# A graph layer and an ODE layer in one kernel: prologue reordered, last Z summed by message chunks, Picard's side work moved ahead of y0

## Chip, cores and metric

The kernel runs on one core of a Trainium2 chip. The metric is device time in microseconds (us), the median of several runs. The engines are called TensorE (PE in the profile), VectorE (DVE), ScalarE (ACT), GpSimd (POOL) and SyncE (SP); SyncE only issues DMAs here, GpSimd issues gathers and scatters and does some elementwise work.

## What is computed

With N = 10000 nodes of D = 512 features, E = 5000 edges with 64 attributes, H = 32:

```python
xn = layernorm(x)
h = mish(concat(xn[src], xn[dst], edge_attr) @ W1 + b1)
messages = mish(h @ W2 + b2)
agg = segment_sum(messages, dst, N)
u = mish(concat(xn, agg) @ W3 + b3)
y = xn + u @ W4 + b4
x = x + layernorm(y) * gamma + beta
z = layernorm(x)                      # rows of z are 10000 times of an ODE
x = x + rk4(y0 = z[0])                # f(y) = W3 tanh(W2 tanh(W1 y + b1) + b2) + b3, one step per row
```

The ODE part needs z of row 0 only (y0), so that one row is computed first, by itself.

## The kernel before

Everything is in f32. A product of two f32 matrices is made in three passes: each operand is split in a high part (ScalarE copies it to a rounded type) and a low part (VectorE subtracts the high part), and the products high×high, high×low and low×high are added in PSUM. PSUM has eight banks, `banks[0]` to `banks[7]`. Each engine has its own list of instructions, written out by hand in the order in which they stand in the kernel (one function per engine: `sync`, `gpsimd`, `scalar`, `vector`, `tensor`), and waits on named semaphores. An engine does its list in order: a wait holds all that stands behind it.

Stages:

- **Prologue.** W1 (two pieces, of the source and target half), its attribute rows with b1, W2 and W3's lower half are loaded by SyncE in five pieces into two staging buffers (`tmp` and `zsum`, used in turn) and split by `edge_weights(n)` and `attr_weights()` on ScalarE and VectorE. A piece is loaded when the low part of the one before it in its buffer is done (`split_lo`). GpSimd gathers the rows of x for block 0, eight gathers of 125 rows (four source, four target), then those of block 1. SyncE also loads the "smalls" (b3, b2, gamma, beta, b4, L454), and fills the table `message_sums` in DRAM with b3 in 20 pieces of 1 MB.
- **Edge blocks.** NE = 10 blocks of 500 edges. Per block: `rows_stats` and `rows_norm` (layer norm of gathered rows), nine `group`s of transposes (four source tiles, four target tiles, attributes) that are copied out as `fTh`, `fTl`, `layer1` (four chunks of 26 matmuls), `layer2` (four chunks of 12). mish takes ScalarE four passes (Exp, Square, Ln, Exp) and VectorE one or two per chunk; the message of a chunk is split into `msgh`, `msgl`. In the window after the next block's layer 1 come the messages times W3 (`messages`, Z of a tile of 125 edges), the split of Z (`z_high`, `z_low`), the sum of edges with the same target inside the tile (`combine`, a product with a 0/1 matrix), `sums_out` (to `zsum`) and a scatter-add of GpSimd (`scatter`; each waits for the one before).
- **Turn.** Block 9 has no next block. After its layer 2 TensorE makes the ODE's small matrices (L1821, L1825), the node 0 row times W3 as 32 one-column products (L1831), then for each of four tiles `messages` and `combine`. Row 0's sum (`row0_add`) is turned to columns (L1811), goes through mish, times W4 (L1847), and through two layer norms to y0. In the order around it, VectorE takes the statistics of the first node tile set and the small matrices between the Z tiles.
- **Picard.** Nine steps find the ODE's path at 16 nodes (`picard`, each: product, Tanh, product, Tanh, product, V copied). The first four steps also hold, on TensorE, ScalarE and VectorE, the transposes and splits of the first four node tiles (`turn_tile`, `x_high`, `x_low`), and the first one the product with `y0b3_wide`.
- **ODE stages** (20 chunks of 500 times and a scan) and **nodes** (20 sets of 500 rows), which follow.

x of the first node set is loaded (SyncE, L563) into memory that holds the staged W3 of the node layer, so that load waits for the 32 one-column products (`row_steps` 8).

```python
            sp.wait_ge(s["row_steps"], 8)
            sp.wait_ge(s["n_lo"], 1)
            for h in range(2):
                x_load(0, 0, h)
```

Of the kernel before, what the change touches and what calls it, by code (L numbers as in the profile page):

```python
# [5 lines left out]
def gnn_ffn_kernel(  # L6
# [81 lines left out]
    with ctx:  # L88
# [272 lines left out]
        STAGE_LAG = 2  # L361
        SUM_LAG = 3
# [73 lines left out]
        def _(sp):  # L436
# [15 lines left out]
            for to, of in (  # L452
                (b3_bc[:, :], row(b3).to_broadcast([128, D])),
                (b2_col[:, :], b2.rearrange("(k p) -> p k", p=128)),  # L454
                (gamma_bc[:, :], row(gamma).to_broadcast([P, D])),
                (beta_bc[:, :], row(beta).to_broadcast([P, D])),
                (b4_bc[:, :], row(b4).to_broadcast([P, D])),
            ):
                sp.dma_start(to, of, allow_slow_non_contiguous=True).then_inc(s["smalls_in"], 16)
# [8 lines left out]
            piece_load(4)  # L468
            sp.wait_ge(s["o_set"], 5)
# [329 lines left out]
        def _(act):  # L799
# [37 lines left out]
            def z_high(i, q, first=False):  # L837
# [4 lines left out]
                nc.scalar.activation(zh[:, q % 2, :], banks[4 + q % 2][0:P, :], ACT.Copy).then_inc(s["z_hi"], 1)  # L842

            def sums_out(i, q, first=False):
# [4 lines left out]
                nc.scalar.activation(zsum[0:P + 1, q, :], banks[4 + q % 2][0:P + 1, :], ACT.Copy).then_inc(s["c_out"], 1)  # L849
# [123 lines left out]
            z_high(NE - 1, 0)  # L973
            act.wait_ge(s["xv_done"], S)
            nc.scalar.activation(shift[:, :, 0], mv[:, :, 0, 1], ACT.Ln, bias=eps_col[0:P, :]).then_inc(s["pre_ln"], 1)
            act.wait_ge(s["pre_ln"], 1)
            nc.scalar.activation(rstd[:, :, 0], shift[:, :, 0], ACT.Exp, scale=-0.5).then_inc(s["pre_ln"], 1)
            for q in range(1, S):
                z_high(NE - 1, q)
                sums_out(NE - 1, q - 1)  # L980
            sums_out(NE - 1, S - 1)
# [11 lines left out]
            nc.scalar.activation(b3_parts(1).bitcast(f32r), b3_parts(0), ACT.Copy).then_inc(s["rhs_hi"], 1)  # L993
            row_guess(21, 1)
# [14 lines left out]
            def x_high(c, w, count):  # L1009
                act.wait_ge(s["xt_up"], count)  # L1010
                nc.scalar.activation(xTh[c][:, :, w * P:(w + 1) * P], turned_of(4), ACT.Copy).then_inc(s["xt_hi"], 1)  # L1011
# [109 lines left out]
        def _(dve):  # L1121
# [199 lines left out]
            def z_low(i, q):  # L1321
                dve.wait_ge(s["z_hi"], S * i + q + 1)
                nc.vector.tensor_tensor(zl[:, q % 2, :], banks[4 + q % 2][0:P, :], zh[:, q % 2, :].bitcast(f32),
                                        ALU.subtract).then_inc(s["z_lo"], 1)

            for part in range(S):
                rows_stats(0, part)
# [4 lines left out]
            for g in range(NT):  # L1332
                group(0, g, first=True)
                if g == 1:
                    edge_weights(0)
            edge_weights(1)
            dve.wait_ge(s["bias_rows"], 2)
            attr_weights()
# [748 lines left out]
```

## Time and profile before

| what | before |
|---|---|
| median of 3 runs | 1248.39 us (1248.01 to 1249.44) |
| profiled execution | 1249.74 us, span 1248.0 |
| TensorE matmul busy | 1139.3 us, 91% |
| VectorE, ScalarE, GpSimd busy | 66%, 68%, 50% |
| chain that ended last | PE 85%, ACT 4%, DVE 4%, POOL 3%, DMA 2% |

The profile is of one execution. Times are from the span's start. The chain of waits is followed back from the last instruction: at each step to what released it. "x8" is a count of instructions, Lnn a line of the kernel before.

### The profile page before, as it was taken

The page shows a single profiled execution, that of the slowest core. Times are in us where ns is not written, and L with a number is a line of the kernel's source. Part 1 is how long each engine was busy: PE and PEld are TensorE (multiplying, and loading weights), DVE is VectorE, ACT ScalarE, POOL GpSimd, SP SyncE. Part 2 cuts the span into 40 slices and gives each one's busy share as a digit, 9 for nine tenths or more (in the row PEclk, how much of TensorE's full clock was granted, in tenths as well). Part 3 has the DMA queues.
Part 4 walks back from the last instruction along what each step waited for, and adds up shares of the span by engine and source line. Part 5 has one row for each costly group of instructions (what it writes and reads, how often), then busy time and mean ns, then how long its engine had stood idle before and what let it go on. Part 6 is the DMA issues. An engine that isn't in the chain of part 4 may idle for free.

```text
span 1248.0 us, 18868 instructions
## 1 busy us (share of the span) xinstructions
PE 1139.3 (91%) x5343; PEld 911.7 (73%) x5343; DVE 818.5 (66%) x1640; ACT 852.5 (68%) x1376; POOL 621.1 (50%) x743
## 2 busy tenths in 40 slices
PE   0569999999999999999569899999999999999994
PEld 0458888888888888877234578888888888888872
DVE  2556677576675766556536677777777777777763
ACT  0567677686776867655327688787877887787861
POOL 4421415324143241212100458777877877787777
PEclk9779999999999999998659999999999999999998
DMA  6599614234142341143530355556666465665433
GB/s 176 176 331 314 179 32 94 58 69 97 29 95 57 70 96 27 25 116 58 100 74 1 110 138 160 139 156 170 171 173 158 138 179 155 187 168 139 129 108 97
DMA packets 85821, 154.42 MB, mean 124 GB/s; under 512 B 45505, under 2 KB 48775, under 8 KB 78018
## 3 DMA queue, kind: packets, MB, share of 16 engines
q1 hardware_dynamic: 51214, 122.96, 35.1%
q0 software_dynamic: 34560, 30.90, 12.3%
q8 instruction: 21, 0.34, 0.1%
q14 instruction: 26, 0.21, 0.1%
HBM read 100.68 MB, written 52.97 MB: 123 GB/s over the span
## 4 chain that ended last, share of the span: by engine, by line
PE 85%; ACT 4%; DVE 4%; POOL 3%; DMA 2%; issue 2%; SPq 0%; POOLq 0%; DVEq 0%; ACTq 0%
PE bank L1699 34%; PE bank L1966 17%; PE bank L1741 17%; PE bank L1703 6%; PE bank L1962 3%; PE bank L2018 1%; PE bank L1917 1%; PE bank L1908 1%; DMA rows<-in_x_dram,dst_cur 1%; PE bank L1767 1%; POOL yb L778 1%; POOL rows L692 1%; PE bank L1768 1%; POOL ob L783 1%; DMA tmp<-in_L_gnn_W_dram 1%
## 5 line engine op out<-in xcount | busy, mean ns | idle before, releaser
L702 POOL DMA_INDIRECT message_sums<-zsum,sum_row_i x36 | 73.6, 2045 | 204.2 <-DMA message_sums<-zsum,sum_row_i 152.0
L1741 PE MATMUL bank<-fTh,W1h 128*128 128x500 f32 x360 | 140.6, 391 | 12.9 <-DVE W1l L1136 12.9
L1699 PE MATMUL bank<-W4h,uTh 128*125 128x512 f32 x320 | 132.2, 413 | 0.0
L1966 PE MATMUL bank<-xTh,W3ah 128*128 128x500 f32 x320 | 130.6, 408 | 0.0
L794 POOL TENSOR_TENSOR xnb<-xraw,b_bc 125x512 f32<-125x512 f32 x80 | 103.8, 1298 | 52.1 <-DVE Pex L1543 52.1
L1699 PE MATMUL bank<-W4h,uTl 128*125 128x512 f32 x320 | 126.2, 394 | 0.0
L1699 PE MATMUL bank<-W4l,uTh 128*125 128x512 f32 x320 | 126.1, 394 | 0.0
L1741 PE MATMUL bank<-fTh,W1l 128*128 128x500 f32 x320 | 125.5, 392 | 0.0
L1741 PE MATMUL bank<-fTl,W1h 128*128 128x500 f32 x320 | 125.3, 392 | 0.0
L1966 PE MATMUL bank<-xTh,W3al 128*128 128x500 f32 x320 | 125.1, 391 | 0.0
L1966 PE MATMUL bank<-xTl,W3ah 128*128 128x500 f32 x320 | 124.4, 389 | 0.0
L1078 ACT ACTIVATE mish<-bank 128x500 f32<-128x500 f32 x80 | 47.1, 588 | 95.3 <-PE bank L1966 95.3
L1500 DVE TENSOR_TENSOR xTl<-bank,xTh 128x500 fp32r<-128x500 f32 x80 | 54.3, 679 | 82.7 <-ACT xTh L1011 82.6
L783 POOL TENSOR_TENSOR ob<-ob,yb 125x512 f32<-125x512 f32 x80 | 103.4, 1293 | 7.9 <-POOL yb L778 2.0
L778 POOL TENSOR_TENSOR yb<-yb,gamma_bc 125x512 f32<-125x512 f32 x80 | 104.0, 1300 | 0.0
L1646 DVE SCALAR_TENSOR_TENSOR u<-mish,bank 128x500 f32<-128x500 f32 x80 | 54.0, 675 | 67.2 <-ACT mish L1090 67.2
L1741 PEld LDWEIGHTS bank<-fTh,W1h 128*128 128x128 f32 x360 | 68.6, 190 | 27.1 <-issue 13.1
L1703 PE MATMUL bank<-ident,rows 125*128 125x125 f32 x320 | 45.4, 292 | 42.1 <-ACT rows L834 36.6
L1197 DVE SCALAR_TENSOR_TENSOR tmp<-tmp,bank 128x500 f32<-128x500 f32 x40 | 27.0, 675 | 75.4 <-ACT tmp L870 75.4
L1106 ACT ACTIVATE yb<-yb,shift,rstd 125x512 f32<-125x512 f32 x80 | 64.2, 802 | 17.1 <-POOL shift L772 17.1
L1703 PEld LDWEIGHTS bank<-ident,rows 125*128 125x128 f32 x320 | 40.4, 153 | 48.3 <-issue 38.0
L681 POOL COPY src_cur<-src_all 125x4 int32 (+1 forms) x10 | 1.9, 189 | 145.7 <-PE bank L1703 145.7
(285 smaller groups left out, 3258.8 us busy)
## 6 DMA issues: line engine op xcount, KB each, us to landing
message_sums<-b_bc SPq DMA_DIRECT2D x20, 1024.0 KB, 10.3
xraw<-in_x_dram SPq DMA_DIRECT2D x40, 448.0 KB
agg<-message_sums SPq DMA_DIRECT2D x20, 896.0 KB
ob<-in_x_dram SPq DMA_DIRECT2D x20, 896.0 KB
out_dram<-ob SPq DMA_DIRECT2D x20, 896.0 KB
steps_in<-sums_by_time SPq DMA_DIRECT2D x60, 62.5 KB
attr<-in_edge_attr_dram SPq DMA_DIRECT2D x20, 125.0 KB
drow_i<-in_dst_dram SPq DMA_DIRECT2D x10, 244.1 KB
```

Source lines behind the costliest of these rows:

```text
L702: nc.gpsimd.indirect_dma_start(message_sums[:, :], bass.IndirectOffsetOnAxis(ap=(sum_row_last if last else sum_row_i)[:, q:q + 1], axis=0) ...
L778: nc.gpsimd.tensor_tensor(yb[:, w, :], yb[:, w, :], gamma_bc[:, :], ALU.mult).then_inc(s["yg_done"], 1)
L783: nc.gpsimd.tensor_tensor(ob[:, c, w, :], ob[:, c, w, :], yb[:, w, :], ALU.add).then_inc(s["yx_done"], 1)
L794: nc.gpsimd.tensor_tensor(xnb[:, c, w, :], xraw[:, c, w, :], b4_bc[:, :], ALU.add).then_inc(s["xnb_done"], 1)
L1078: nc.scalar.activation(mish[:, k, :], banks[q][:, 0:R], ACT.Exp).then_inc(s["ne_done"], 1)
L1106: nc.scalar.activation(yb[:, w, :], yb[:, w, :], ACT.Identity, bias=shift[:, f, 1:2], scale=rstd[:, f, 1:2]).then_inc(s["yn_done"], 1)
L1500: nc.vector.tensor_tensor(xTl[c][:, :, cols], turned_of(4), xTh[c][:, :, cols].bitcast(f32), ALU.subtract).then_inc(s["xt_lo"], 1)
L1646: nc.vector.scalar_tensor_tensor(u[:, k, :], mish[:, k, :], 1.0, banks[q][:, 0:R], ALU.subtract, ALU.mult, reverse0=True).then_inc(s["u_do ...
L1699: op = nc.tensor.matmul(to, l, r, start=(m == 0), stop=(m == len(passes) - 1))
L1703: op = nc.tensor.transpose(to, of, ident[0:P, 0:P])
L1741: op = nc.tensor.matmul(banks[m][:, 0:R], l, r, start=(n == 0), stop=(n == len(passes) - 1))
L1966: op = nc.tensor.matmul(banks[m][:, 0:R], l, r, start=False, stop=(n == len(passes) - 1))
```

## The change

It has three parts. On SyncE, the smalls are loaded after the fifth weight piece and no longer before the first wait. On ScalarE and VectorE the splits of W1 and of the attribute rows come before the layer norm of block 0. In the turn, TensorE sums the four Z tiles of block 9 chunk by chunk of the message into four banks (`LAST`), with the one-column products (`row_part`) around the four `combine`s; x's statistics come behind row 0's mish on VectorE. The small matrices and the transposes of the first four node tiles (into banks 4 to 7, `TURNED`) come behind the product with W4 on TensorE, that is while VectorE makes y0; three low parts (`parts_low`) move from ahead of y0 into the first Picard step.

ScalarE at the program's start; `e_lnv`, `e_rstd` and `rows` are block 0's layer norm, `fTh` the groups. Before:

```order
L822 ACTIVATE e_lnv<-e_mv,eps_col 125x8
L824 ACTIVATE e_rstd<-e_lnv 125x8
L834 ACTIVATE rows<-rows,e_shift,e_rstd 125x512 x4
L801 ACTIVATE W1h<-tmp 128x2048
L828 ACTIVATE fTh<-bank 128x4x125 x4
L801 ACTIVATE W1h<-zsum 128x2048
L828 ACTIVATE fTh<-bank 128x4x125 x4
L828 ACTIVATE fTh<-bank 128x500
L801 ACTIVATE W1h<-tmp 128x512
L801 ACTIVATE W1l<-tmp 64x512
...
L801 ACTIVATE W2h<-zsum 128x2048
```

And now:

```order
L803 ACTIVATE W1h<-tmp 128x2048
L803 ACTIVATE W1h<-zsum 128x2048
L803 ACTIVATE W1h<-tmp 128x512
L803 ACTIVATE W1l<-tmp 64x512
L803 ACTIVATE W1l<-tmp 1x512 x2
L824 ACTIVATE e_lnv<-e_mv,eps_col 125x8
L826 ACTIVATE e_rstd<-e_lnv 125x8
L836 ACTIVATE rows<-rows,e_shift,e_rstd 125x512 x4
L830 ACTIVATE fTh<-bank 128x4x125 x8
L830 ACTIVATE fTh<-bank 128x500
L803 ACTIVATE W2h<-zsum 128x2048
```

All of W1 now stands ahead of the layer norm, and no split between the groups. VectorE's list is changed alike.

TensorE after block 9's layer 2; in brackets the semaphores that an instruction waits for. Before:

```order
L1821 MATMUL bank<-fW1T,fW 128x128 [waits o_mats_in]
...
L1825 MATMUL bank<-fb,fW1T 128x1 [waits o_consts_in]
...
L1831 MATMUL bank<-row_cols,node_staging 128x1 [waits n_staged,row_steps]
L1831 MATMUL bank<-row_cols,node_staging 128x1 x15
L1699 MATMUL bank<-W3h,msgh 125x512 [waits c_out,lo_done]
...
L1699 MATMUL bank<-W3h,msgh 125x512 [waits c_out]
...
L1767 MATMUL bank<-zh,same 126x512 [waits same_made,z_lo]
```

And now:

```order
L1835 MATMUL bank<-W3h,msgh 125x512 [waits c_out,lo_done]
...
L1835 MATMUL bank<-W3h,msgh 125x512 [waits m_done]
...
L1835 MATMUL bank<-W3h,msgh 125x512 [waits lo_done]
...
L1844 MATMUL bank<-row_cols,node_staging 128x1 [waits n_staged,row_steps]
L1844 MATMUL bank<-row_cols,node_staging 128x1 x7
L1774 MATMUL bank<-zh,same 126x512 [waits same_made,z_lo]
...
L1844 MATMUL bank<-row_cols,node_staging 128x1 x8
L1818 MATMUL bank<-ident,b_bc 128x1 [waits row_steps,row0_sum]
```

Z no longer waits for the copies of the tile before (`c_out` with each tile) but only for the low part of a chunk (`lo_done`) and for free banks; the products on the staged weights are halved around the combines.

VectorE between row 0's mish and `row_y`, the first layer norm of the row. Before:

```order
L1447 TENSOR_TENSOR row_cols<-row_cols 128x4 [waits row_sides,row_steps]
L1449 MEMSET zeros 128x500
L1450 MEMSET Pex 128x1
L1451 MEMSET y0b_wide 128x512
L1453 TENSOR_TENSOR steps_rhs<-steps_in,steps_rhs 32x512 [waits rhs_hi]
L1455 TENSOR_TENSOR b_rows<-b_rows 1x512
L1458 COPY y0b_wide<-fb 128x16 [waits y0_wide]
L1461 TENSOR_TENSOR row_y<-bank,row_norm_b 1x512 [waits row_steps]
```

And now:

```order
L1428 TENSOR_TENSOR row_cols<-row_cols 128x4 [waits row_sides,row_steps]
L1433 BN_STATS stats<-xraw 125x6 [waits x_in]
...
L1433 BN_STATS stats<-xraw 125x6 [waits x_in1]
...
L1436 BN_AGGR mv<-stats 125x2 [waits xs_done]
...
L1437 COPY y0b<-fb 128x4
L1438 MEMSET zeros 128x500
...
L1440 MEMSET y0b_wide 128x512
L1443 COPY y0b_wide<-fb 128x16 [waits y0_wide]
L1148 TENSOR_SCALAR var_eps<-mv 125x4 [waits pre_ln]
...
L1447 SCALAR_TENSOR_TENSOR shift<-mv,rstd 125x4 [waits pre_newton]
L1450 TENSOR_TENSOR row_y<-bank,row_norm_b 1x512 [waits row_steps]
```

x's statistics, aggregates and Newton step, which stood among the Z tiles, now stand directly ahead of `row_y`; two low parts have left this place.

The diff, cut to its core:

```diff
+        LAST = (4, 5, 0, 1)
+        TURNED = (4, 5, 6, 7)
@@ sync
             attr_load(0, 1)
-            for to, of in (
-                (b3_bc[:, :], row(b3).to_broadcast([128, D])),
...
-                sp.dma_start(to, of, allow_slow_non_contiguous=True).then_inc(s["smalls_in"], 16)
             sp.wait_ge(s["split_lo"], PIECE_LO[0])
...
             piece_load(4)
+            for to, of in (
+                (b3_bc[:, :], row(b3).to_broadcast([128, D])),
...
+                sp.dma_start(to, of, allow_slow_non_contiguous=True).then_inc(s["smalls_in"], 16)
@@ scalar
+            edge_weights(0)
+            edge_weights(1)
+            attr_weights()
             rows_rstd(0)
             rows_norm(0, 0)
             rows_norm(0, 1)
-            edge_weights(0)
             for g in range(NT):
                 group(0, g, first=True)
-                if g == S - 1:
-                    edge_weights(1)
-            attr_weights()
             edge_weights(3)
             edge_weights(4)
-            act.wait_ge(s["smalls_in"], 16 * SMALLS)
             act.wait_ge(s["split_lo"], PIECE_LO[4])
             layer1(0, first=True)
             window(0, z=False)
+            act.wait_ge(s["smalls_in"], 16 * SMALLS)
...
-            for it in range(S):
-                picard(it)
-                x_high(0, it, it + 1)
-            with act.Fori(S, PICARD) as it:
+            for w in range(S):
+                x_high(0, w, w + 1, TURNED[w])
+            with act.Fori(0, PICARD) as it:
                 picard(it)
@@ vector
-            for part in range(S):
-                rows_stats(0, part)
+            edge_weights(0)
+            edge_weights(1)
+            rows_stats(0, 0)
+            rows_stats(0, 1)
+            dve.wait_ge(s["bias_rows"], 2)
+            attr_weights()
+            rows_stats(0, 2)
+            rows_stats(0, 3)
...
+            z_low(NE - 1, 0, LAST[0])
+            z_low(NE - 1, 1, LAST[1])
+            for q in range(2, S):
+                z_low(NE - 1, q, LAST[q])
+                row0_add(NE - 1, q - 2)
+            for q in range(S - 2, S):
+                row0_add(NE - 1, q)
             row_wait(8)
...
             for it in range(S):
                 picard(it)
-                x_low(0, it, it + 1)
+                x_low(0, it, it + 1, TURNED[it])
...
+                    parts_low()
@@ tensor
             layer2(NE - 1, t=False)
-            pe.wait_ge(s["o_mats_in"], 16 * O_MATS)
             for k in range(KD):
...
+                pe.wait_ge(s["lo_done"], 2 * KD * NE - KD + k + 1)
+                for q in range(S):
+                    if k == 0 and q < 2:
+                        pe.wait_ge(s["c_out"], S * (NE - 2) + 3 + q)
+                    elif k == 0:
+                        pe.wait_ge(s["m_done"], 2 * KD * NE - KD + q - 1)
+                    cols = slice(q * P, (q + 1) * P)
+                    for n, (l, r) in enumerate(((msgh, W3h), (msgh, W3l), (msgl, W3h))):
+                        op = nc.tensor.matmul(banks[LAST[q]][0:P, :], l[:, k, cols], r[:, k, :], start=(k == 0 and n == 0),
+                                              stop=(k == KD - 1 and n == 2))
...
+            row_part(0)
+            row_part(1)
             for q in range(S):
-                messages(NE - 1, q)
-                if q:
-                    combine(NE - 1, q - 1)
-            combine(NE - 1, S - 1)
+                combine(NE - 1, q, LAST[q])
+            row_part(2)
+            row_part(3)
...
+            pe.wait_ge(s["c_out"], S * NE)
+            for w in range(S):
+                pe.wait_ge(s["xn_done"], w + 1)
+                turn_tile(TURNED[w], xraw[:, 0, w, :], "xt_up")
             pe.wait_ge(s["y0_made"], 1)
```

## Rows read from the trace of the kernel before

**Rows 1.** Chain of waits, 0 to 140 us: start, length, engine, tile, line.
```profile
15.76 9.76 DMA rows<-in_x_dram,dst_cur
...
33.45 1.80 ACT W1h L801
...
37.02 2.21 DVE W1l L1128
...
40.99 5.02 DMA tmp<-in_L_gnn_b_dram
...
66.05 0.49 ACT tmp L858
...
70.75 4.76 DVE e_stats L1159 x8
...
76.67 0.58 ACT tmp L858
...
106.80 23.55 PE bank L1741 x104
```

**Rows 2.** Timeline, 0 to 100 us: start, length, engine; in brackets idle before.
```profile
36.94 2.28 DVE L1128 TENSOR_TENSOR W1l<-tmp,W1h 128x2048 fp32r<-128x2048 f32 x1
...
38.02 2.29 POOL L692 DMA_INDIRECT rows<-in_x_dram,src_cur  x1 [0.30 <-issue]
...
42.66 0.66 DVE L1184 TENSOR_TENSOR fTl<-bank,fTh 64x500 fp32r<-64x500 f32 x1
...
50.14 0.76 PE L1741 MATMUL bank<-fTh,W1h 128*128 128x500 f32 x1 [12.93 <-DVE W1l L1136]
```

**Rows 3.** Windows: the third number from the end is TensorE's granted clock.
```profile
50.00:60.00 10.00, 9.86 (x33) 8.10 (x34) 2.71 (x2) 3.83 (x2) 0.00 (x0) 0.73 0.63 180
574.00:576.00 2.00, 2.00 (x13) 2.00 (x12) 1.70 (x3) 0.93 (x3) 0.00 (x0) 0.56 0.34 35
```

**Rows 4.** Timeline, 95 to 110 us: block 2's last gather and its first statistics.
```profile
96.56 1.21 POOL L692 DMA_INDIRECT rows<-in_x_dram,dst_cur  x1 [0.30 <-issue]
...
108.35 1.28 DVE L1159 BATCH_NORM_STATS2 e_stats<-rows 125x6 f32<-125x512 f32 x2 [0.85 <-DMA rows<-in_x_dram,dst_cur]
```

**Rows 5.** Chain of waits, 540 to 715 us: the turn from edges to nodes.
```profile
572.02 4.70 PE bank L1831 x32
...
577.96 5.64 DMA xraw<-in_x_dram
583.62 1.29 DVE stats L1407 x2
...
596.27 0.61 ACT zh L842
...
598.41 0.61 ACT zsum L849
...
599.79 1.06 PE bank L1811 x8
...
602.62 6.45 PE bank L1847 x8
609.10 0.69 DVE row_y L1461
...
621.77 0.20 DVE V L1494
```

**Rows 6.** Timeline, 575 to 591 us: last low parts, block 9's first scatter.
```profile
575.69 1.45 DVE L1215 TENSOR_TENSOR msgl<-tmp,msgh 128x500 fp32r<-128x500 f32 x2
...
590.31 1.97 POOL L702 DMA_INDIRECT message_sums<-zsum,sum_row_last  x1 [7.50 <-DMA message_sums<-zsum,sum_row_i]
```

**Rows 7.** Timeline, 600 to 665 us: V of Picard steps 2, 8 and 9.
```profile
628.49 0.18 DVE L1505 COPY V<-bank 16x32 f32<-16x32 f32 x1 [0.42 <-PE bank L1876]
...
644.07 0.18 DVE L1505 COPY V<-bank 16x32 f32<-16x32 f32 x1 [2.02 <-PE bank L1876]
...
646.28 0.18 DVE L1505 COPY V<-bank 16x32 f32<-16x32 f32 x1 [2.03 <-PE bank L1876]
```

More of the change, by code:

```diff
@@ L841, in z_high, with sums_out @@
                     act.wait_ge(s["c_up"], S * i + q - 1)
[L842 to L844 removed]
+                bank = banks[4 + q % 2 if at is None else at]
+                nc.scalar.activation(zh[:, q % 2, :], bank[0:P, :], ACT.Copy).then_inc(s["z_hi"], 1)
+            def sums_out(i, q, first=False, at=None):
                 act.wait_ge(s["c_up"], S * i + q + 1)
@@ L971, in _ @@
             layer2(NE - 1, t=False, ahead=False)
[L973 to L981, printed above, removed]
+            z_high(NE - 1, 0, at=LAST[0])
+            z_high(NE - 1, 1, at=LAST[1])
+            for q in range(2, S):
+                z_high(NE - 1, q, at=LAST[q])
+                sums_out(NE - 1, q - 2, at=LAST[q - 2])
+            for q in range(S - 2, S):
+                sums_out(NE - 1, q, at=LAST[q])
             act.wait_ge(s["row_steps"], 11)
@@ L1433, in _ @@
-            row0_add(NE - 1, 2)
-            row0_add(NE - 1, 3)
             row_wait(10)
@@ L1818, in _, with row_part @@
             layer2(NE - 1, t=False)
-            pe.wait_ge(s["o_mats_in"], 16 * O_MATS)
             for k in range(KD):
-                op = nc.tensor.matmul(banks[7][:, 0:128], fW3[:, k, :], fW1T[:, k, :], start=(k == 0), stop=(k == KD - 1))
-            op.then_inc(s["o_mat_up"], 1)
-            pe.wait_ge(s["o_consts_in"], 16 * O_EARLY)
-            for k in range(KD):
-                op = nc.tensor.matmul(banks[7][:, 128:129], fW1T[:, k, :], fb3[:, k:k + 1], start=(k == 0), stop=(k == KD - 1))
-            op.then_inc(s["o_slope_up"], 1)
+                pe.wait_ge(s["lo_done"], 2 * KD * NE - KD + k + 1)
+                for q in range(S):
+                    if k == 0 and q < 2:
[6 more added lines that the diff above has]
+                                              stop=(k == KD - 1 and n == 2))
+                    if k == KD - 1:
+                        op.then_inc(s["z_up"], 1)
             pe.wait_ge(s["row_steps"], 7)
             pe.wait_ge(s["n_staged"], 16)
-            for m in range(KD):
+            def row_part(m):
                 for k in range(KD):
@@ L1849, in _, with turn_tile @@
             op.then_inc(s["row_steps"], 1)
+            pe.wait_ge(s["o_mats_in"], 16 * O_MATS)
+            for k in range(KD):
+                op = nc.tensor.matmul(banks[0][:, 0:128], fW3[:, k, :], fW1T[:, k, :], start=(k == 0), stop=(k == KD - 1))
+            op.then_inc(s["o_mat_up"], 1)
+            pe.wait_ge(s["o_consts_in"], 16 * O_EARLY)
+            for k in range(KD):
+                op = nc.tensor.matmul(banks[0][:, 128:129], fW1T[:, k, :], fb3[:, k:k + 1], start=(k == 0), stop=(k == KD - 1))
+            op.then_inc(s["o_slope_up"], 1)
+            def turn_tile(bank, of, done):
+                for k in range(KD):
+                    turn(banks[bank][:, k * 128:k * 128 + P], of[:, k * 128:(k + 1) * 128], s[done] if k == KD - 1 else None)
+            pe.wait_ge(s["c_out"], S * NE)
+            for w in range(S):
+                pe.wait_ge(s["xn_done"], w + 1)
+                turn_tile(TURNED[w], xraw[:, 0, w, :], "xt_up")
             pe.wait_ge(s["y0_made"], 1)
@@ L1859, in _ @@
             for k in range(KD):
-                op = nc.tensor.matmul(banks[4][H:KV, 0:H], y0b3[:, k, :], fW1T[:, k, 0:H], start=(k == 0), stop=(k == KD - 1))
+                op = nc.tensor.matmul(banks[3][H:KV, 8:8 + H], y0b3[:, k, :], fW1T[:, k, 0:H], start=(k == 0), stop=(k == KD - 1))
             op.then_inc(s["a_up"], 1)
@@ L1863, in _ @@
             pe.wait_ge(s["o_slope"], 3)
-            def turn_tile(bank, of, done):
-                for k in range(KD):
-                    turn(banks[bank][:, k * 128:k * 128 + P], of[:, k * 128:(k + 1) * 128], s[done] if k == KD - 1 else None)
             def picard(it):
@@ L1882, in _ @@
                     for k in range(KD):
-                        op = nc.tensor.matmul(banks[6][:, 0:H], y0b3_wide[:, k, :], fW1T[:, k, 0:H], start=(k == 0), stop=(k == KD - 1))
+                        op = nc.tensor.matmul(banks[3][:, 64:64 + H], y0b3_wide[:, k, :], fW1T[:, k, 0:H], start=(k == 0), stop=(k == KD - 1))
                     op.then_inc(s["wide_up"], 1)
-                pe.wait_ge(s["xn_done"], it + 1)
-                if it:
-                    pe.wait_ge(s["xt_lo"], it)
-                turn_tile(4, xraw[:, 0, it, :], "xt_up")
             with pe.Fori(S, PICARD) as it:
```

115 lines of the change are left out of this document (56 added, 59 removed).

## Prediction

> **What bounds the kernel now.** I read the chain of waits first, since it says what the end hangs on. From block 1 on and again in the node stage it is one matmul after another, TensorE without a gap; nothing of that is touched, so a shift before it is kept. The change works on the two stretches where TensorE waits: the first 95 us, and the turn from edges to nodes (570 to 648).
>
> In the prologue the chain [rows 1] runs from the last gather of block 0 (issued 15.76, landed 25.5) through the layer norm to the split of W1: ScalarE's copy (1.80), VectorE's low part (2.21). Only then is the buffer free in which the attribute weights are staged; their load lands 5.02 after its last issue, at 46.0. The timeline [rows 2] shows what it costs: TensorE stands 12.93 before layer 1 begins at 50.14, so its transposes were done at 37.2. After that the chain follows ScalarE: second exponential at 66.05, then eight statistics of block 1 (4.76), third exponential at 76.67, and only behind that the normalised rows of block 1 that TensorE needs. So my marker for the prologue is the third exponential.
>
> In the turn, the chain [rows 5] goes through 32 one-column products (4.70), the load of x, Z and its sums node tile by node tile, row 0's columns (599.79), the product with W4 (602.62, 6.45), y0's chain on VectorE (609.10 on), and nine Picard steps from V at 621.77.
>
> **Prologue, step by step.** VectorE ends the ninth group at 42.66+0.66 = 43.32 [rows 2]. Ahead of it lie W1's copy and W1's low part, 1.80+2.21 = 4.0 [rows 1], which now run while the gathers are on their way, like the attribute splits. So layer 1 can start at 39.3, 10.8 earlier. A chunk of it is 26 of 104 matmuls of 23.55 [rows 1], 5.9: two chunks end at 51.1. The second exponential then follows TensorE instead of the late W3 split and comes at 51.1 where it was at 66.05, 14.9 earlier. W3 doesn't hold the first one: its low part follows W2's on VectorE, 39.3+2×2.28 (the W1 row [rows 2] has the same shape) = 43.9, before chunk one ends at 45.2. Behind the second exponential all is as before, the third one too: **gain 14.9**.
>
> To this comes a shift of the gathers. SyncE issues five broadcast and column loads (about 1 MB) no longer before the gathers land but after W3's. In their place come the attribute weights and W2 (1 MB), sooner. Against the change works VectorE: W1's two low parts fall among the eight gathers that GpSimd issues. The rows show that this hurts. A gather alone takes 1.21 [rows 4]; the one begun at 38.02 took 2.29 [rows 2] and ended at 40.31, 1.09 after the low part that had begun at 36.94 ended (39.22): it stood still until then. Two low parts cost between 2×(2.29-1.21) = 2.2 and 2×2.28 = 4.6; I take 2.7, near the lower end, since a gather that began before the low part isn't held. The last gather is then issued at 18.5. From issue to landing it took 9.76 [rows 1] with the small loads in front; bounds are the 5.02 of the attribute load and 11.8 (96.56 to 108.35 [rows 4], under the table fill). I take 5.5, nearer to the low end with the small loads gone: landed at 24.0, **gain 1.5**, between 4.7 (no stall, 5.02) and -4.6 (both held whole, 9.76).
>
> The Trainium skill (SBUF — State Buffer, Who interferes with whom) says that a VectorE instruction with two SBUF inputs shuts out a GpSimd one that reads SBUF, but infers that a two-tensor operation leaves descriptor generation alone. By that inference the gathers would be issued at the old times and this term would be 4.2 rather than 1.5; the 2.29 row speaks for the first half of the rule, and I go by the row.
>
> Two costs are set against this. The clock: layer 1 began at half clock before, and the slice of 50 to 60 has 0.73 [rows 3], 5.4 us at half, worth 2.7. With 2 us of idleness ahead instead of 13 it may stay full (then the start at 39.3 holds as computed), or not (2.7 lost, since the second exponential now waits for TensorE). I take half, **-1.4**. And the table fill starts earlier (some 18 us, since SyncE gets there sooner), on top of block 1's gathers: their last issue was at about 47 and stays there, for now W2's and W3's low parts stand in its way instead of W1's. At 11.8 [rows 4] it lands at 58.5; VectorE asks for these rows after half the statistics, 70.75+2.4 less 16 = 57. So up to 3 may be lost; I count none, since only the later half of the fill was as dense as in that row.
>
> Sum of the prologue: 14.9+1.5-1.4 = **15.0**, between 6 and 19.
>
> **The turn, step by step.** After layer 2 the small matrices and the 32 one-column products no longer come first, and Z is summed chunk by chunk into four banks. The last two low parts end at 577.14 (575.69+1.45 [rows 6]), the first of these at 576.4; the two chunks that hang on them are 24 matmuls of 0.23, so all four Z stand at 582.0 (before, the last one ended after 596, for each tile waited for the other's copies). Then half of the one-column products, 2.35, to 584.4. The first two Z are split meanwhile. One Z from copy to sum took 596.27 to 598.41, 2.14 [rows 5]; the first sum is up at 585.2, the third follows 2.1 later, the fourth 1.5 behind it: 588.8. The other half of the one-column products: 2.35 at full clock, 4.7 at half. The clock was at 0.56 in 574 to 576, 4 us after the last wide matmul [rows 3], so it will be low here: I take 3.8, 592.6. On the way ScalarE's last copy must wait until the scatter before has left its buffer, at 590.3 [rows 6]; that is covered by the products, with VectorE's addition done at 591.6. Row 0's columns start at 592.7, 7.1 earlier.
>
> But the load of x waits for the same products (its tile lies on their weights), and VectorE now takes its statistics before row_y. Before, SyncE's first issue of it was at 576.7 and its second half was taken up at 583.62 [rows 5]: 6.9. Now 592.6+6.9 = 599.5, statistics 1.29, then aggregates, three fills and a Newton step, in all some 16 small operations, an estimate of 3.1 at 0.2 each: 603.9. TensorE's side: 592.7+2.8 (599.79 to 602.62 [rows 5]) + 0.9 for half clock + 6.8 for the W4 product all at half clock = 603.2. So x is the later one, and row_y starts at 603.9 instead of 609.10: **gain 5.2**. From there to V the chain is the same; the small matrices, eight short operations on VectorE, lie under TensorE's products with y0 and cost nothing as long as those last longer.
>
> Picard: from V at 621.77 to the second step's V at 628.49 were 6.7, with a tile's transposes among them; from there seven steps, 17.8 to 646.28, though a step without a tile takes 644.07 to 646.28 = 2.21 [rows 5, 7]. Now the first two take an estimated 6.2 (VectorE has three low parts more in the first, and TensorE no transposes), seven more 15.5: 21.7 against 24.5, **gain 2.8**. The transposes and copies of the tiles fall into ScalarE's and TensorE's wait for y0.
>
> Sum of the turn: **8.0**, between 4 and 10.
>
> **Total**: 23.0. The profiled execution took 1249.74 (span 1248.0, 1.74 around it), so 1226.7; it stands 1.35 above the median of the runs, so for the median **1225.4**.
>
> **Rivals.** (a) The gathers decide: two full stalls (4.6) and the old 9.76 put block 0's rows 4.6 later than before instead of 1.5 sooner, and block 1's cost 3. Then the prologue gives 6: 1234. For it: the 2.29 row; against: less is queued ahead. Chance 0.14. (b) x decides: its load shares the queues with the time rule's and a scatter and lands 4 later, with all of VectorE's y0 chain behind it: 1229.4. Chance 0.16. (c) The moved Picard work wasn't on the path, since VectorE's low parts hold the first step as long as the tiles held all four: 2.8 less, 1228.2. Chance 0.08. (d) **Slower**: the clock. TensorE starts after a thin stretch of transposes; if it stayed at half through layers 1 and 2 of block 0, these 152 matmuls would cost as much again, 152/104×23.55 = 34.4, 1258. It decides from 23 us at half clock's loss on. Against: the clock rose 5.4 us after layer 1 began [rows 3]. Chance 0.03. (e) Better: GpSimd isn't held (1.5 becomes 4.2) and the clock stays full (1.4): 1221. Chance 0.07.
>
> **Numbers.** The forecast, within 2.5 of 1225.4, has 0.52. The range 1219 to 1234 takes in (b), (c), (e) and the mild half of (a). About 0.2% (2.5 us) is what a measurement tells apart here; all but (d) are faster by more: 0.96 faster, 0.01 the same, 0.03 slower.
>
> **What would show it.** Right: layer 1 begins at 37 to 40, the third exponential at 59 to 62, and TensorE's later times are all some 15 earlier; Z's last chunk ends 12 us after layer 2 with no gap of ScalarE's copies in it; row_y waits for x, not for TensorE; nine Picard V copies 2.2 apart from the third on. Wrong: VectorE waiting for block 0's or 1's gathers longer than 3; the one-column products or the columns waiting for the scatter; a second half of x later than 8 us after its issue.

## The result and the profile after

The changed kernel takes 1230.11 us (median of 4 runs, 1229.24 to 1230.79), the kernel before beside it 1248.91: a ratio of 0.9848, 95% interval 0.9833 to 0.9864. It is 18.8 faster; 23.0 was forecast (1225.4), with a range of 1219 to 1234.

| what | before | after |
|---|---|---|
| profiled execution | 1249.74 us, span 1248.0 | 1229.24 us, span 1227.5 |
| third exponential | 76.67 | 65.30 |
| last Z complete | 596.23 | 571.26 |
| row_y (first layer norm of row 0) begins | 609.10 | 593.98 |
| V copied (Picard begins) | 621.77 | 604.85 |
| first product of the time grid | 647.91 | 627.66 |

The two profiles differ by 20.5, more than the medians, since the one before lies 0.8 above its median and the one after 0.9 below its own. Lnn are lines of the kernel that a row is from.

The timeline of the changed kernel in the prologue (start, length, engine; idle before in brackets):

```profile
9.10 2.29 DVE L1132 TENSOR_TENSOR W1l<-tmp,W1h 128x2048 fp32r<-128x2048 f32 x1 [6.07 <-ACT W1h L803]
9.72 2.75 POOL L694 DMA_INDIRECT rows<-in_x_dram,src_cur  x1 [0.30 <-issue]
...
14.86 0.39 SPq L448 DMA_DIRECT2D zsum<-in_L_gnn_W_dram  x1
...
18.61 1.21 POOL L694 DMA_INDIRECT rows<-in_x_dram,dst_cur  x1 [0.30 <-issue]
...
28.72 2.47 DVE L1163 BATCH_NORM_STATS2 e_stats<-rows 125x6 f32<-125x512 f32 x4 [4.03 <-DMA rows<-in_x_dram,dst_cur]
...
42.49 0.50 PE L1748 MATMUL bank<-fTh,W1h 128*128 128x500 f32 x1 [2.35 <-DVE fTl L1188]
...
65.30 0.57 ACT L862 ACTIVATE tmp<-bank 128x500 f32<-128x500 f32 x1
```

VectorE's low parts of W1 (at 9.10, and a second at 11.90) hold two gathers, as forecast from [rows 2]: these take 2.75 and 2.50 instead of 1.21 [rows 4], and each ends 1.1 after the low part beside it. The last gather goes at 18.61, forecast 18.5. But it lands 10.1 later (28.7, VectorE waits 4.03 for it), no sooner after its issue than before the change (9.76 [rows 1]); the forecast was 5.5. Between the two stands W2's load (14.86). Layer 1 begins at 42.49, forecast 37.8. From there all is as forecast: the third exponential comes 22.8 later.

The same view at the turn:

```profile
580.43 0.31 SPq L535 DMA_DIRECT2D xraw<-in_x_dram  x1
...
584.23 5.08 PE L1861 MATMUL bank<-node_staging,row_cols 128*1 128x512 f32 x8 [1.66 <-DVE row_cols L1428]
...
590.10 1.29 DVE L1433 BATCH_NORM_STATS2 stats<-xraw 125x6 f32<-125x512 f32 x2 [3.69 <-DMA xraw<-in_x_dram]
...
593.98 0.67 DVE L1450 TENSOR_TENSOR row_y<-bank,row_norm_b 1x512 f32<-1x512 f32 x1
...
601.87 1.05 PE L1883 MATMUL bank<-one_col,y 1*128 1x1 f32 x8 [1.32 <-DVE y L1470]
...
604.85 0.18 DVE L1492 COPY V<-bank 2x32 f32<-2x32 f32 x1
...
627.66 6.40 PE L1920 MATMUL bank<-ruleT,V_guess 128*128 128x500 f32 x10 [1.06 <-DVE V_guess L1538]
```

Z is complete at 571.26; the edge blocks end 10.98 earlier than before, so in the times of before that is 582.24, forecast 582.0. x is issued at 580.43; its second half is taken up 9.7 later, at 590.10, where it took 6.9 in [rows 5]. TensorE is through with W4's product at 589.3, and row_y waits for x until 593.98. The products with y0 (601.87) take 1.05 where they took 1.86.

### The profile page after: what moved, and what is told of

Read it like the earlier page. It is cut to its first block, busy times and chain, and to the rows that moved or that the text cites. A ratio compares the mean times of both kernels' runs of the same rounds, so it can differ in the third digit from the quotient of the medians.

```text
span 1227.5 us, 18878 instructions
## 1 busy us (share of the span) xinstructions
PE 1132.5 (92%) x5343; PEld 909.3 (74%) x5343; DVE 818.5 (67%) x1640; ACT 852.5 (69%) x1376; POOL 622.9 (51%) x743
## 4 chain that ended last, share of the span: by engine, by line
PE 86%; DVE 4%; ACT 3%; POOL 3%; issue 2%; DMA 2%; POOLq 0%; SPq 0%; DVEq 0%; ACTq 0%
PE bank L1706 33%; PE bank L1748 18%; PE bank L1988 18%; PE bank L1710 5%; PE bank L1984 3%; PE bank L2040 1%; PE bank L1939 1%; PE bank L1930 1%; POOL rows L694 1%; DMA rows<-in_x_dram,dst_cur 1%; PE bank L1774 1%; PE bank L1835 1%; POOL yb L780 1%; DMA xraw<-in_x_dram 1%; PE bank L1775 1%
## 5 line engine op out<-in xcount | busy, mean ns | idle before, releaser
L1706 PEld LDWEIGHTS bank<-W4h,uTl 128*125 128x125 f32 x320 | 59.4, 186 | 15.0
```

Of the source, the lines that this page charges most:

```text
L1706: op = nc.tensor.matmul(to, l, r, start=(m == 0), stop=(m == len(passes) - 1))
```

## The experiments

Every run has runs of the kernel before beside it: median 1248.88 beside runs 1, 2, 3 and 8, 1248.33 beside 4, 6, 7 and 9, and 1247.76 beside 5, 10, 11 and 12. The changed kernel has 1230.11 beside the first result and 1230.22 beside the last four; the differences to it below are to these two medians.

**1 and 2. One part of the change at a time.** The first is the kernel before with the prologue's hunks of the diff, the second with all others.

> The kernel before with the new order of the prologue alone. Theory: the two stretches don't touch each other, and the prologue is worth what its traces show at the end of the edge phase, 10.98 us: 1248.9 - 11.0 = 1237.9 (1236.9 to 1238.9), with the third exponential at 65.3 and layer 1 of block 0 at 42.5. Rival: part of it is given back at the turn, because the scatters and the load of x then meet in another way: 1240 or more, with less than 9 left at the start of the node stage.

Measured 1237.94 (1237.48 to 1238.03), ratio 0.9910, 0.9897 to 0.9923: 10.9, as the theory says. In its profile layer 1 begins at 43.23 and the third exponential at 66.02, both 0.7 later than the theory has them.

> The kernel before with the new turn alone (Z along the message chunks, the node transposes and small matrices out of Picard), prologue as before. Theory: worth 18.8 - 11.0 = 7.8 by the medians, up to 9.4 by the two traces: 1239.5 to 1241.1, with row 0's sum row_y 4 us earlier against the end of layer 2, from row_y to V some 10.8 instead of 12.7, and from V to the first product of the time grid 22.8 instead of 26.1. Rival: a part of these 9.4 came from the prologue's order (other phases of the DMA queues): under 7, 1242 or more.

Measured 1243.01, and the runs lie far apart (1240.10 to 1245.16); ratio 0.9951, 0.9936 to 0.9965. That is 5.9, the rival's number. Its profile (1242.31):

```profile
605.34 0.67 DVE L1450 TENSOR_TENSOR row_y<-bank,row_norm_b 1x512 f32<-1x512 f32 x1
...
613.29 1.86 PE L1883 MATMUL bank<-one_col,y 1*128 1x1 f32 x8 [1.38 <-DVE y L1470]
...
618.01 0.18 DVE L1492 COPY V<-bank 2x32 f32<-2x32 f32 x1
```

From row_y to V it is 12.67, not 10.87: the products with y0 take 1.86 here. And x takes 10.4 from its first issue (591.10) to its second half (601.46), which with an issue 0.4 later puts row_y 1.1 later behind Z than in the changed kernel (23.8 instead of 22.7). Together 2.9: that is what the turn lacks in this profile, 6.3 gained between the end of layer 2 and the time grid against 9.3. Both differ between runs of one kernel or another below. The rival's cause isn't shown by that; the parts' sum, 16.8 against 18.8, stays open.

**3. W2's load behind the gathers.**

```diff
             sp.wait_ge(s["split_lo"], PIECE_LO[1])
+            sp.wait_ge(s["dst_in"], 16 * S)
             piece_load(3)
```

> The changed kernel, in which SyncE issues W2's load (1 MB) only when block 0's gathers have landed. Theory T1: the last gather takes 10.09 us from issue to landing because W2's load, issued at 14.86, shares the DMA engines with it. Without it the gathers land some 5.5 after the last issue at 18.6, at 24 to 25: layer 1 starts at 38 to 39 and the third exponential comes at 60.5 to 62, 1225.5 to 1227. W2 itself, issued at 24.5, is there by 35 and isn't waited for (its copy stands at 40.86 now). Theory T2: the gathers' own 2 MB, issued late because VectorE's low parts hold them, set the landing: it stays at 27.5 to 29, 1229 to 1231.

Measured 1227.83 (1225.85 to 1229.76), 2.3 less than the changed kernel. The DMA view of the last gathers (from 18.5 us on; the last column is the median time from issue to landing, of two gathers in this run and of the last one in the changed kernel), of this run and then of the changed kernel:

```profile
rows<-in_x_dram,dst_cur POOLq DMA_INDIRECT x2, 5.0
```

```profile
rows<-in_x_dram,dst_cur POOLq DMA_INDIRECT x1, 10.1
```

And this run's timeline:

```profile
24.06 0.39 SPq L448 DMA_DIRECT2D zsum<-in_L_gnn_W_dram  x1
24.66 0.69 DVE L1141 TENSOR_TENSOR W1l<-tmp,W1l 1x512 fp32r<-1x512 f32 x1
...
25.38 2.47 DVE L1164 BATCH_NORM_STATS2 e_stats<-rows 125x6 f32<-125x512 f32 x4
...
39.80 0.49 PE L1749 MATMUL bank<-fTh,W1h 128*128 128x500 f32 x1 [1.70 <-DVE fTl L1189]
```

The gathers have landed by 24.06, when SyncE goes on: where the forecast had them, with the same hold by VectorE. T1's mechanism is right: W2's 1 MB made the delay of 4.7. The profile's windows show the same: from 22 to 24 us the 16 DMA engines have a mean busy share of 1.09 in the changed kernel (the last but one column) and of 0.28 in this run.

```profile
22.00:24.00 2.00, 0.00 (x0) 0.00 (x0) 0.69 (x1) 1.16 (x2) 0.00 (x0) 1.00 1.09 247
```

The Trainium skill (DMA: Bandwidth & Descriptors, Issuing engines are not separate DMA queues) says that DMAs run on the same 16 DMA engines and interleave, whichever engine issued them; these rows show what that costs a gather here. Only 2.7 of the 4.7 reach layer 1 (39.80), for now VectorE's low parts of the attribute rows (the second at 24.66) stand ahead of the statistics, which no longer wait for a DMA. So T1's times were missed: layer 1 by 0.8, the median by 0.8.

**4. W1's low parts on GpSimd, behind the gathers.**

```diff
+            for n in range(2):
+                _, hi, lo = edge_pieces[n]
+                pool.wait_ge(s["split_hi"], PIECE_HI[n])
+                nc.gpsimd.tensor_tensor(lo, staging[n % 2], hi.bitcast(f32), ALU.subtract).then_inc(s["split_lo"], 1)
...
-            edge_weights(0)
-            edge_weights(1)
```

> The changed kernel, in which GpSimd makes W1's two low parts itself, behind its eight gathers of block 0, so that nothing of VectorE's holds them; W1's attribute rows are staged in two slots of their own and loaded at the start; W2 and W3 are loaded when the low parts are done. Theory H: VectorE's hold cost the gathers 2.85 (last issue 18.61 instead of 15.76). They go at 15.8 and land 5.2 later (as with W2's load late: issued 18.85, landed by 24.06), at 21; the statistics of the target rows are done by 23.6, layer 1 starts 13.8 behind the landing, at 35 to 36, and the third exponential comes 6 to 7 earlier than at 65.3: 1223 to 1224. Rival B: the bytes decide (2 MB of W1 and 2 MB of rows ahead of them), not the issue: they land at 23.5 to 24 again, layer 1 at 37.5 to 38.5, 1225 to 1226. Rival C: the late loads of W2 and W3 hold ScalarE ahead of layer 1's exponentials, or GpSimd's low parts last past 36 and hold layer 1 itself: 1227 or more.

Measured 1231.44 (1226.81 to 1234.09), no gain. Its timeline and its last gather's landing:

```profile
16.98 4.50 POOL L727 TENSOR_TENSOR W1l<-tmp,W1h 128x2048 fp32r<-128x2048 f32 x1
17.17 9.32 DVE L1141 TENSOR_TENSOR W1h<-tmp,W1h 64x512 fp32r<-64x512 f32 x1 [13.93 <-ACT W1l L806]
21.43 4.50 POOL L727 TENSOR_TENSOR W1l<-zsum,W1h 128x2048 fp32r<-128x2048 f32 x1
...
43.69 0.50 PE L1749 MATMUL bank<-fTh,W1h 128*128 128x500 f32 x1 [1.86 <-DVE fTl L1191]
```

```profile
rows<-in_x_dram,dst_cur POOLq DMA_INDIRECT x1, 9.2
```

The gathers go at 1.21 each (the last at 15.74), so the hold is VectorE's. But the last lands at 24.9, not at 21: with W2's load out of the way, the hold that the prediction priced at 2.7 cost nothing. That is rival B's result; its reason, the bytes ahead, isn't shown. The DMA engines' mean busy share here is 0.41 from 20 to 22 and 0.33 from 22 to 24, so as a whole they weren't full while the last rows came in. And the small loads, about 1 MB too, were ahead of the gathers before the change, yet those landed at 25.5. Why W2 weighs more, and what keeps the landing near 24 without it, is open. Rival C's number came in another way: VectorE's attribute low part, 0.69 elsewhere, took 9.32, until GpSimd's second subtraction had ended, and everything of VectorE's stood behind it (statistics at 27.24, layer 1 at 43.69). The Trainium skill (SBUF — State Buffer, Who interferes with whom) says that a VectorE instruction with two SBUF inputs contends with GpSimd's reads. The row of 9.32 agrees: here it is VectorE's instruction that stood, behind GpSimd's.

**5. All low parts where nothing waits for them.** W2 and W3 loaded behind the gathers, the attribute rows staged in two slots of their own, their low parts behind the rows' normalisation:

```diff
-            sp.wait_ge(s["split_lo"], PIECE_LO[0])
...
+            sp.wait_ge(s["dst_in"], 16 * S)
             piece_load(3)
-            sp.wait_ge(s["split_lo"], PIECE_LO[2])
             piece_load(4)
...
             rows_norm(0, 1)
+            dve.wait_ge(s["bias_rows"], 2)
+            attr_weights()
```

> The changed kernel with W2's and W3's loads behind the landing of block 0's gathers, W1's attribute rows staged in two slots of their own and loaded at the start, and VectorE's two attribute low parts moved behind the normalisation of the rows. In the run with W2 late alone the gathers landed at 23.9, but VectorE took the statistics of the target rows only at 25.38, held by these low parts. In the run with the low parts on GpSimd the gathers were issued 3.1 earlier and landed no earlier (24.9): the bytes ahead of them decide, not VectorE's hold. Theory: landing at 24, statistics at once, layer 1 at 38 to 38.6 instead of 39.80, third exponential at 61 to 61.5, 1226 to 1226.7 (3.5 to 4 less than the changed kernel, 1.3 less than with W2 late alone). Rival: W3's load, now beside W2's, or the attribute rows at the start, make something else late (the gathers land past 25.3, or ScalarE's copy of W3 waits): 1227.5 or more.

Measured 1227.12 (1226.22 to 1229.99), 3.1 less than the changed kernel beside it (1230.22). Its timeline:

```profile
23.86 2.47 DVE L1162 BATCH_NORM_STATS2 e_stats<-rows 125x6 f32<-125x512 f32 x4 [1.92 <-DMA rows<-in_x_dram,dst_cur]
...
38.36 0.49 PE L1747 MATMUL bank<-fTh,W1h 128*128 128x500 f32 x1 [1.60 <-DVE fTl L1187]
...
61.17 0.57 ACT L861 ACTIVATE tmp<-bank 128x500 f32<-128x500 f32 x1
```

Landing, layer 1 and exponential stand where the theory has them, the last two 4.1 before those of the changed kernel's first profile; the median is 0.4 above its range. The last gather went at 18.51 here, held by VectorE, and landed no later than that of run 4, issued at 15.74.

**6. The time rule's loads later.** The block of twelve loads, with its wait for `c_up`, moved behind `x_load(1, 1, h)`.

> The changed kernel, in which SyncE issues the twelve loads of the time rule behind the second load of x instead of straight behind the first (which they reach at 582.06, 0.4 after it). Theory R: these loads made the first load of x take 9.7 us to its second half (6.9 before the change, where they came later). Without them its half is there 7 after the first issue, at 587.4; row_y starts 2.3 to 2.7 earlier than at 593.98, 1227.4 to 1228. Theory S: the scatter beside it (issued at 579.24, 17 us until the next one could go) slows the load: still 9 us or more, 1229 to 1231. For the time grid the rule must be there at 627; issued at 590 it is, under both.

Measured 1230.22 (1228.85 to 1235.13), theory S's number and the changed kernel's own. The profile (1230.14):

```profile
581.03 0.31 SPq L535 DMA_DIRECT2D xraw<-in_x_dram  x1
...
588.98 1.29 DVE L1433 BATCH_NORM_STATS2 stats<-xraw 125x6 f32<-125x512 f32 x2 [2.05 <-DMA xraw<-in_x_dram]
...
600.75 1.86 PE L1883 MATMUL bank<-one_col,y 1*128 1x1 f32 x8 [1.33 <-DVE y L1470]
```

The second half is taken up 7.95 after the first issue; in the ten profiles in which the rule's loads followed x's closely and VectorE waited for that half, it was 9.3 to 10.7. So theory R holds in part, for 1.4 to 2.7; the last 1.0, to the 6.9 of before, is open. row_y comes 20.8 after Z is complete instead of 22.7. The time doesn't show it: the products with y0, 1.86 here, take back 1.7 of these 1.9, and Z itself is complete 0.8 later than in the changed kernel's first profile. This is one profile.

**7. Node transposes back in Picard.**

```diff
-            for w in range(S):
-                pe.wait_ge(s["xn_done"], w + 1)
-                turn_tile(TURNED[w], xraw[:, 0, w, :], "xt_up")
...
                     op.then_inc(s["wide_up"], 1)
+                pe.wait_ge(s["xn_done"], it + 1)
+                turn_tile(TURNED[it], xraw[:, 0, it, :], "xt_up")
```

> The changed kernel with the four node tiles' transposes and their copies put back behind the first four Picard steps, the rest of the change kept. Theory P: the move was worth two things. Picard itself: from V to the first product of the time grid 25.5 to 26.1 instead of 22.8 (2.8 to 3.3). And the clock: without the 16 transposes just ahead, the products with y0 run at half clock again (1.86 a group instead of 1.05), row_y to V 12.7 instead of 10.8 (1.9). Together 4.7 to 5.2: 1234.8 to 1235.3. Rival P1: Picard alone, 1233. Rival P2: VectorE's low parts hold the first steps whatever TensorE does: under 1.5, 1231.5 or less.

Measured 1237.03 (1234.71 to 1237.90), 6.9 more:

```profile
603.48 1.83 PE L1881 MATMUL bank<-one_col,y 1*128 1x1 f32 x8 [11.70 <-DVE y L1471]
...
608.18 0.18 DVE L1493 COPY V<-bank 2x32 f32<-2x32 f32 x1
...
634.91 5.28 PE L1920 MATMUL bank<-ruleT,V_guess 128*128 128x500 f32 x7 [1.06 <-DVE V_guess L1539]
```

From V to the time grid it is 26.7 instead of 22.8: 3.9, so P2 is out. The products with y0 take 1.83, as theory P has it, but so they do in run 12, the changed kernel itself, whose profile (1229.83) is the fairer one to compare with: there row_y to V is 12.6, here 12.7. The rest of what this profile loses against it is x, whose second half came 10.7 after its issue (9.3 there): row_y is 2.2 later. So of theory P the first half is shown, larger than forecast; the second isn't, and P1's cause, Picard alone, isn't ruled out, though its 1233 wasn't met. That the transposes alone keep the clock up doesn't follow: of nine profiles with them ahead of y0 and nothing between, one (the changed kernel's first) has both groups of eight products at 1.05, one the first group alone (run 5), seven have 1.86.

**8 and 9. x's load earlier.** All of `row_part` ahead of the combines:

```diff
             row_part(0)
             row_part(1)
+            row_part(2)
+            row_part(3)
             for q in range(S):
                 combine(NE - 1, q, LAST[q])
-            row_part(2)
-            row_part(3)
```

> The changed kernel, in which all 32 one-column products stand ahead of the four combinations, so that x's tile is free at 571.3 + 3.4 = 574.6 instead of 580.4. Theory: row_y waits for x's side alone (TensorE's product with W4 is done at 589.3, row_y starts at 593.98). x is issued at 574.7 and lands by 584.4 even if it takes 9.7 again; its side is through at 588.3, TensorE's at 588.4 (the columns start behind VectorE's last addition at 579.8, not behind the products at 580.4): row_y at 588.5, gain 5.5, 1224.6 (1224 to 1226). Rival A: x isn't what row_y waits for (VectorE's order or ScalarE holds it): under 2 us gained, 1228.5 or more. Rival B: the combinations, 3.3 later, hold the scatters and row 0's sum: row_y not before 591, 1227.

Measured 1228.48 (1227.63 to 1228.99), 1.6 less: rival B's mechanism, with the clock on top. x went at 576.13, but the combinations' products took 0.63 to 0.79 each (0.39 to 0.50 in the changed kernel; the granted clock from 576 to 578 is 0.50 here), row 0's columns began at 582.99 instead of 580.74, and row_y at 591.62 (Z, too, was complete 1.3 later here). Then the products between the second and third combination:

> The changed kernel with the 32 one-column products in one piece between the second and the third combination. The run with all of them ahead of the combinations freed x's tile early, but TensorE then did the combinations at half clock and 3.3 later, row 0's columns came later, and the products with y0 were back at half clock. Here the first two combinations go first (they are ready when Z ends), so the third and fourth Z are split while the one-column products run. Theory: x is issued 3.5 to 4 us earlier than in the changed kernel, its side is through before TensorE's, row 0's columns start where VectorE's last addition lets them (within 0.5 of the changed kernel, against the end of Z's chunks), and row_y comes 4 to 5 earlier; with the products with y0 at full clock 1225 to 1226, with them at half clock 1.9 more, 1227 to 1228. Rival: the combinations slip again and row_y gains under 3: 1228.5 or more.

Measured 1225.90 (1225.45 to 1227.28), ratio 0.9819, 0.9804 to 0.9834. Its timeline:

```profile
575.80 0.31 SPq L535 DMA_DIRECT2D xraw<-in_x_dram  x1
...
585.24 1.29 DVE L1433 BATCH_NORM_STATS2 stats<-xraw 125x6 f32<-125x512 f32 x2 [0.38 <-DMA xraw<-in_x_dram]
...
588.75 1.16 PE L1867 MATMUL bank<-fW1T,fW 128*128 128x128 f32 x8
...
589.12 0.67 DVE L1450 TENSOR_TENSOR row_y<-bank,row_norm_b 1x512 f32<-1x512 f32 x1
...
597.23 1.86 PE L1883 MATMUL bank<-one_col,y 1*128 1x1 f32 x8 [1.99 <-DVE y L1470]
```

x is issued at 575.80, its side and TensorE's (the next product begins at 588.75) end together, and row_y comes at 589.12, 4.9 sooner, with Z complete within 0.1 of the changed kernel's first profile. So it was x that held row_y in the changed kernel. The products with y0 take 1.86.

**10. TensorE busy until y0 comes.** In addition the block of the small matrices' products (`o_mats_in` to `o_slope_up`) moved behind the loop of `turn_tile`.

> The run with the one-column products between the second and the third combination, and with it the 16 products of the small matrices moved from straight behind W4's product to behind the node tiles' transposes, so that TensorE works until y0 comes. Theory K: the products with y0 run at half clock (1.86 a group, 1.05 at full) because TensorE has stood still or done little in the microseconds ahead; with the 16 products there it is at full clock when y0 comes, from row_y to V 10.8 instead of 12.8, 1224 (1225.9 - 1.9). Rival L: the clock at that point doesn't hang on this stretch (in the changed kernel's profile and in the run with the rule's loads late the same transposes, ending 1.33 ahead of y0's products, had 1.05 in the one and 1.86 in the other); it stays a matter of the run, 1225.5 to 1227, with 1.86 in the profile.

Measured 1227.56 (1226.72 to 1228.14), more than run 9. Its timeline:

```profile
591.31 0.67 DVE L1450 TENSOR_TENSOR row_y<-bank,row_norm_b 1x512 f32<-1x512 f32 x1
...
597.22 1.92 PE L1875 MATMUL bank<-fW1T,fW 128*128 128x128 f32 x8
...
598.93 1.20 PE L1879 MATMUL bank<-fb,fW1T 128*128 128x1 f32 x8
...
600.07 1.05 PE L1883 MATMUL bank<-one_col,y 1*128 1x1 f32 x8
```

The clock came as theory K has it: 1.05, and again in run 11 (596.26). Its price doesn't: the 16 products, at a granted clock of 0.51 from 596 to 598, themselves last until 600, and y0's first product waits for them. So row_y to V (602.97) is 11.7; that is 1.2 less than run 9's 12.8, not 1.9. The run is slower than run 9 all the same, because row_y comes 2.2 later: Z is complete 1.1 later, and the 32 one-column products take 4.73 instead of 3.63, so that x is issued 1.1 later behind Z. Neither follows from the edit; both are open.

**11. Runs 5 and 10 together.**

> The two runs above in one kernel: prologue with the weights' loads behind the gathers and the attribute low parts later, turn with the one-column products in one piece and the small matrices behind the transposes. The two stretches don't touch: the gains against the changed kernel add up, 3.7 and 4.2 (6.1 if the clock theory K holds): 1220.5 to 1222.5. Rival: something that the earlier end of the turn meets (the last scatter, the load of the sums, the time rule) gives it back: 1224 or more.

Measured 1223.09 (1220.87 to 1223.95), ratio 0.9794, 0.9781 to 0.9808: 7.1 less than the changed kernel beside it, and faster than both kernels. Against the expected range it is 0.6 more; the products with y0 start late here too (1.05 at 596.26, 9.2 after row_y, 7.9 in the changed kernel).

**12. The changed kernel once more.**

> The changed kernel once more, unaltered, beside these. Its four times stood in two pairs, 1229.3 and 1230.8, and the profile of the lower pair had the products with y0 at full clock. If the clock at that point makes the pairs, a profile near 1230.8 or above has them at 1.86, from row_y to V 12.7; one near 1229.3 has 1.05 and 10.8. If a profile near 1229.3 shows 1.86, or one near 1230.8 shows 1.05, something else makes them.

Measured 1230.22 (1229.35 to 1231.40), profile 1229.83:

```profile
601.22 1.86 PE L1883 MATMUL bank<-one_col,y 1*128 1x1 f32 x8 [1.31 <-DVE y L1470]
...
605.95 0.18 DVE L1492 COPY V<-bank 2x32 f32<-2x32 f32 x1
```

The windows of the changed kernel's first profile and of this one (the third number from the end is the granted clock):

```profile
602.00:604.00 2.00, 1.75 (x16) 1.66 (x16) 1.58 (x9) 1.44 (x3) 0.00 (x0) 1.00 0.30 42
```

```profile
602.00:604.00 2.00, 1.75 (x9) 1.66 (x9) 0.88 (x7) 2.00 (x5) 0.00 (x0) 0.50 0.34 41
```

The products have 1.86 and row_y to V is 12.6, yet the profile lies between the pairs. So the clock at this place changes between runs of one kernel and costs some 1.8; that it makes the pairs isn't shown.

## Why the prediction was right, and where it was not

**Prologue, forecast 15.0, measured 11.4 at the third exponential and 10.9 in the time (run 1).**
- 14.9 for W1 ahead of the layer norm: right to 0.3. From landing to layer 1 the forecast has 13.8, the trace 13.8; from the second exponential to the third 10.6 before ([rows 1]), 10.7 now.
- 1.5 for the gathers: the step that failed. Of the landing the prediction says "I take 5.5, nearer to the low end with the small loads gone"; the same paragraph says that W2's 1 MB comes in their place, and then doesn't count it. It lasted 10.1; the gathers landed 3.2 later than before instead of 1.5 sooner, 4.7 worse. Without W2 there it is 5.0 (run 3). The far end that was kept for the range, 9.76, was near; rival (a) came true in this half, not in its stalls held whole nor in block 1.
- 2.7 for VectorE's hold: right as a hold, wrong as a price: issued 3.1 sooner, the gathers land no sooner (run 4). By the inference of the Trainium skill (SBUF — State Buffer, Who interferes with whom) that the prediction weighed, all would have gone at 1.21; the rows of the changed kernel have 2.75 and 2.50.
- -1.4 for the clock: not lost. Layer 1 starts 2.35 after the last transposes, and the windows of the changed kernel have the clock at 1.00:

```profile
40.00:46.00 6.00, 3.65 (x17) 2.93 (x16) 5.59 (x7) 4.62 (x5) 5.09 (x4) 1.00 0.96 307
...
50.00:60.00 10.00, 10.00 (x46) 8.33 (x45) 3.33 (x6) 5.29 (x9) 0.00 (x0) 1.00 0.89 303
```

15.0 - 4.7 + 1.4 = 11.7, against 11.4.

**Turn, forecast 8.0, measured 7.9 as the rest of the time (18.8 less run 1's 10.9), 9.3 by the two traces.**
- Z at 582.0: 582.24.
- row_y 5.2: it gained 4.1. x's load, taken as 6.9, lasted 9.7 (2.8 lost); SyncE issued it 1.2 sooner than forecast (the one-column products took 1.84 and 3.39 where the forecast has 2.35 and 3.8), and VectorE's small operations took 0.5 less. Rival (b) had this mechanism, at 4; the loads of the time rule are a half of it or more by run 6's one profile, and that x holds row_y is shown by run 9.
- From row_y to V, forecast the same: 1.8 shorter, since y0's products ran at full clock in that profile. Run 12, the same kernel, has them at half clock, as seven of the nine profiles have: the 1.8 can't be called the change's.
- Picard 2.8: 3.3, and 3.9 by run 7. Rival (c) is out.

11.0 + 4.1 + 1.8 + 3.3 = 20.2 of the 20.5 between the traces. That the turn's 7.9 lies so near to 8.0 is partly luck: row_y gained 1.1 less and Picard at least 0.5 more than forecast, and the turn alone (run 2) gave 5.9. Rival (d), the clock low in block 0, didn't come: layer 1's clock was full. Rival (e) had the clock and not the gathers.

Of the prediction's own signs, Z's chunks (11.9 after layer 2), row_y waiting for x and the V copies 2.0 to 2.2 apart came. Layer 1 (42.49, said 37 to 40) and the third exponential (65.30, said 59 to 62) didn't, and two signs of being wrong came: VectorE waited 4.03 for block 0's last gathers, and x's second half was taken up 9.7 after its issue. So the time fell in the range while two loads were mis-sized.

## What to carry to other kernels

When loads change places, count those that come into the place, not only those that leave it: a load that nobody needs yet should wait for the one that somebody does. A wait that is taken away is worth what is late next: of the 4.7 us, VectorE's next instruction kept 2. And where a piece of work is split to let something else go first, see which half the longest transfer hangs on.

## What was not expected of the hardware

- In these traces VectorE and GpSimd hold each other up in both directions. An indirect gather issued during a VectorE subtraction of two SBUF tiles took 2.75 instead of 1.21, and such a subtraction took 9.32 instead of 0.69 beside two of GpSimd's (run 4). A subtraction of an SBUF tile from a PSUM bank didn't hold one, in the trace of the kernel before:

```profile
39.14 3.60 DVE L1187 TENSOR_TENSOR fTl<-bank,fTh 128x500 fp32r<-128x500 f32 x6
...
40.62 1.21 POOL L692 DMA_INDIRECT rows<-in_x_dram,dst_cur  x1 [0.30 <-issue]
```

- The same 16 transposes, 3.56 and 3.57 long and ending 1.3 ahead, were followed by products at full clock in one profile of the changed kernel and at half clock in another (rows of run 12). With the small matrices' products behind the transposes, so that TensorE worked until y0's products began, these had full clock in both runs that tried it.
